# A triangle's last 128-column block as three fp32r products instead of one fp32 product

### Which function is being tuned?

```python
h = _L0_tok_ref(...)      # K = 2 * einsum('chn,hnl->chl', Cc, exp(dtA * l)).real: 64 x 128 rows of 1024
h = concatenate([cls_tok, h], axis=1)                       # 64 x 129 rows of 1024
# attention part: a long causal convolution of the normalised rows
y = irfft(rfft(layernorm(h), n=2L) * rfft(K, n=2L), n=2L)[..., :L]      # L = 1024
h = h + y + D * layernorm(h)
# feed-forward part: x @ W_base.T + b, and 8 low-rank experts gated by a sparsemax
h = h + ffn(layernorm(h))
```

### What was edited?

The matmul of L483 becomes a call of `three` on `h1_hi`, `h1_lo` and the first 128 columns of `t_hi`, `t_lo`. So each of the two triangles of each tile ends in three fp32r products of 128 columns instead of one fp32 product of 128 columns. `t_first`, the copy that fills it, its semaphore `t_first_s` and TensorE's wait for it go away. The input `h1_t` is still written and read by other engines as before. The result differs from before only in rounding: low x low is left out.

```diff
-        t_first = sb("t_first", [P, P])
...
             for j in range(4 * bank, hi - 1):
                 three(pe, p_a[:, j * P:hi * P], h1_hi[:, j, :], h1_lo[:, j, :], t_hi[:, 0:(hi - j) * P], t_lo[:, 0:(hi - j) * P],
                       start and j == 4 * bank, False)
-            return pe.matmul(p_a[:, (hi - 1) * P:hi * P], h1_t[:, hi - 1, :], t_first[:, :], start=False, stop=stop)
+            return three(pe, p_a[:, (hi - 1) * P:hi * P], h1_hi[:, hi - 1, :], h1_lo[:, hi - 1, :], t_hi[:, 0:P], t_lo[:, 0:P], False, stop)
...
             pe.wait_ge(S["t_hi_s"], 1)
-            pe.wait_ge(S["t_first_s"], 1)
             pe.wait_ge(S["t_split"], 1)
...
             dve.tensor_tensor(t_lo[:, 0:6 * P], p_f[:, 0:6 * P], t_hi[:, 0:6 * P].bitcast(F32), sub).then_inc(S["t_split"], 1)
-            dve.tensor_copy(t_first[:, :], p_f[:, 0:P]).then_inc(S["t_first_s"], 1)
             products(1, 1)
```

More of the change, by code:

```diff
@@ L197, in build @@
                  "s4_re s4_d s4_sq s4_v s4_sum s4_at s4_b s4_k s4_kt s4_ktc cum_in cum_mm cum_done "
-                 "t_rev t_hi_s t_first_s t_split t_sum_s t_sum_hi_s t_sum_done lb_hi_s lb_done "
+                 "t_rev t_hi_s t_split t_sum_s t_sum_hi_s t_sum_done lb_hi_s lb_done "
                  "w_mean w_cent cls_s h2_tr cum_blk w_tr w_hi_s w_lo_s ar_mean ar_cent ar_hi_s ar_done size_rest rest_done "
```

### What does the profiler show before the change?

How to read it: one execution, slowest core, us unless ns; L and a number is a source line. 1 busy time by engine, 2 the same in 40 slices (tenths; PEclk the granted TensorE clock), 3 DMA queues, 4 the chain that set the end, 5 groups by cost and what they waited for, 6 DMA issues and landing times.

```text
span 1456.2 us, 26138 instructions
## 1 busy us (share of the span) xinstructions
PE 1423.7 (98%) x8495; PEld 1379.7 (95%) x8495; DVE 1058.8 (73%) x2400; ACT 975.3 (67%) x963; POOL 1088.3 (75%) x1276
## 2 busy tenths in 40 slices
PE   3999999999999999999999999999999999999998
PEld 3799999999999999999999999999999999999998
DVE  8888777777777777777777777777777777777753
ACT  8768776667667667666766766766666676676661
POOL 5888877877777787787787778778778777877841
PEclk8999999999999999999999999999999999999999
DMA  6123333333333323333333333333333333333331
GB/s 228 34 58 78 80 94 76 79 79 76 79 79 82 81 71 92 77 77 81 76 79 79 79 80 75 90 79 74 84 76 79 79 77 79 78 90 79 63 83 44
DMA packets 286905, 117.43 MB, mean 81 GB/s; under 512 B 267865, under 2 KB 276578, under 8 KB 286882
## 3 DMA queue, kind: packets, MB, share of 16 engines
q1 hardware_dynamic: 286882, 117.14, 33.0%
HBM read 16.71 MB, written 33.82 MB: 35 GB/s over the span
## 4 chain that ended last, share of the span: by engine, by line
PE 94%; DVE 3%; POOL 2%; DMA 1%; issue 0%; ACT 0%; DVEq 0%; POOLq 0%; ACTq 0%
PE p_f L459 21%; PE p_f L460 21%; PE p_f L461 20%; PE p_a L459 7%; PE p_a L460 7%; PE p_a L461 7%; PE p_b L459 3%; PE p_b L461 3%; PE p_b L460 3%; PE p_a L483 2%; DVE h_halves L336 1%; PE p_b L634 0%; DVE h_t L332 0%; POOL h_bias L1005 0%; DMA h<-kpad 0%
## 5 line engine op out<-in xcount | busy, mean ns | idle before, releaser
L459 PE MATMUL p_f<-wa_hi,h_hi 128*128 128x386 f32 (+1 forms) x1560 | 536.5, 344 | 2.1 <-issue 2.1
L460 PE MATMUL p_f<-wa_lo,h_hi 128*128 128x386 f32 (+1 forms) x1560 | 530.6, 340 | 0.0
L461 PE MATMUL p_f<-wa_hi,h_lo 128*128 128x386 f32 (+1 forms) x1560 | 529.8, 340 | 0.0
L459 PEld LDWEIGHTS p_f<-wa_hi,h_hi 128*128 128x128 f32 x1560 | 295.3, 189 | 8.0 <-issue 2.5
L460 PEld LDWEIGHTS p_f<-wa_lo,h_hi 128*128 128x128 f32 x1560 | 295.1, 189 | 3.0
L461 PEld LDWEIGHTS p_f<-wa_hi,h_lo 128*128 128x128 f32 x1560 | 294.2, 189 | 0.0
L1205 DVE BATCH_NORM_STATS2 st<-h 128x6 f32<-128x512 f32 x260 | 167.3, 685 | 119.1 <-ACT h L789 112.3
L811 ACT ACTIVATE h_t<-h 128x2048 uint16<-128x2048 uint16 x63 | 120.5, 1912 | 155.9 <-DVE h L1273 155.9
L935 POOL TENSOR_TENSOR g_a<-g_a,g_b 128x1024 f32<-128x1024 f32 x64 | 154.4, 2412 | 55.1 <-DVE g_b L1220 55.1
L954 POOL TENSOR_TENSOR h_lo<-h_t,h_hi 128x1024 fp32r<-128x1024 f32 x65 | 156.3, 2405 | 13.6 <-ACT h_hi L838 13.6
L789 ACT ACTIVATE h<-h_turned 128x2048 uint16<-128x2048 uint16 x64 | 163.3, 2552 | 0.0
(11 more groups left out here) (220 smaller groups left out, 3132.9 us busy)
## 6 DMA issues: line engine op xcount, KB each, us to landing
out<-res SPq DMA_DIRECT2D x129, 256.0 KB, 3.0
x_in<-in_x SPq DMA_DIRECT2D x64, 128.0 KB, 2.1
early<-in_w_base SPq DMA_DIRECT2D x4, 512.0 KB, 10.3
h_bias<-in_w_base SPq DMA_DIRECT2D x2, 512.0 KB, 6.9
res<-in_w_base SPq DMA_DIRECT2D x2, 512.0 KB, 8.8
h_turned<-h_halves SPq DMA_TRANSPOSE x64, 3.7
h_turned<-h_t SPq DMA_TRANSPOSE x63, 3.7
biases<-in_biases SPq DMA_DIRECT2D x1, 552.0 KB, 12.3
```

Of the source, the lines that this page charges most:

```text
L459: pe.matmul(o, x_hi, y_hi, start=start, stop=False)
L460: pe.matmul(o, x_hi, y_lo, start=False, stop=False)
L461: return pe.matmul(o, x_lo, y_hi, start=False, stop=stop)
```

### How fast was the old version?

| | us |
|---|---|
| median of 3 runs (1456.29 to 1456.47) | 1456.38 |
| the profiled execution's own time | 1458.05 |
| its span | 1456.2 |
| TensorE matmuls busy | 1423.7 (98%) |
| TensorE weight loads busy | 1379.7 (95%) |
| VectorE, ScalarE, GpSimd busy | 1058.8, 975.3, 1088.3 |
| mean granted clock of TensorE (1 = 2.4 GHz) | 0.992 |

### What was expected?

TensorE, gapless in the steady part, was taken as the bound; 130 products dearer by 0.120 us add 15.6 us to the profiled 1458.05, and less 1.67 to the median this gives 1472.0 us, range 1467.5 to 1475.5.

### Did it help?

Change in run time: +0.99%.

The changed kernel takes 1471.84 us at the median (1470.05 to 1471.97, 4 runs) against 1456.43 us: 15.4 us more, a ratio of 1.0099 with a 95% interval of 1.0087 to 1.0112. Forecast were 1472.0 us in a range from 1467.5 to 1475.5, slower with a chance of 0.87. The profiled execution took 1471.76 us with a span of 1470.0; the span grew by 13.8 us. Why these two differences, 15.4 and 13.8, are not the same is the subject of the last experiments.

What follows compares the result with a forecast made beforehand.

Steps and rivals of the forecast that it cites:

- What bounds the kernel: Whole span: TensorE, busy 98%, without gaps in the steady steps, so its added time reaches the end undiminished.
- What the change removes: Line 483, last block of each triangle: 130 fp32 products at 0.225 us each, nearly all weight loads.
- What it adds: Same blocks: three fp32r slots of 0.115 us, 0.345 a product; 0.120 dearer, 15.6 us over 130 (12.9 to 17.3).
- The sign set for it: In the changed blocks: starts 0.108 to 0.12 us apart, block 0.58 for 0.46 us, step 21.68 for 21.44.
- the 16-column product of the setup: Line 526, fp32 with full weights: slot 0.216 us at half clock, so 0.108 us a load at 2.4 GHz.
- The sum: Whole kernel: profiled execution 1458.05 plus 15.6 is 1473.65; less 1.67 to the median, 1472.0 us.
- The small parts and who could be late: Setup copy counted 0 (bounds -0.3 and 0), moved buffers 0; TensorE's other step waits have 1.8 us or more room.
- Nothing of it is absorbed: Steps of TensorE: nothing is added to the 15.6 us and none of it disappears in waits.
- (a): Short fp32r products bound by columns, not loads: slot 0.062 us, -4.9 us, 1451.5 us; chance 0.08.
- (b): Short fp32r products with partly hidden load: slot 0.085 us at the midpoint, +3.9 us, 1460.3 us; chance 0.06.
- (c): Short fp32r streams run at plain fp32 rate: 0.225 us each, +58.5 us, 1514.9 us; chance 0.02.
- (d): Lengthening absorbed by idle time of PE in the steps: 1456.4 us; chance 0.02.

Runs made afterwards that it cites:

- the last experiments: Seven unread fp32r products fill TensorE's last-step wait: kernel before 1456.59 us, changed kernel 1469.99 us, changed kernel with the setup copy kept 1470.22 us.
- half the change: Against the kernel before, only the second triangle of each tile gets the three fp32r products; 1463.62 us, ratio 1.0048.
- the run with 192 columns: Kernel before with 192 instead of 128 moving columns in the plain fp32 product; 1469.63 us, ratio 1.0080.
- the filled kernels: Kernel before and changed kernel, each with seven unread 512-column fp32r products in TensorE's 1.8 us wait of the last step; 1456.59 and 1469.99 us.
- the 64-column run: Changed kernel with 64 instead of 128 moving columns in the three short fp32r products; 1471.13 us, ratio 1.0098 to the kernel before.

### Why the prediction came out as it did

**What bounds the kernel**: right. PE is without gaps before and after, half the change gives half the cost, and nobody else became late.

**What the change removes**, 0.225 us a block: 0.005 high, it is 0.220 by the steps, and its reason, two weight loads, holds (64 columns cost the same). One thing was not in it: at 128 columns the fp32 product's stream is about as long as its loads, which only the run with 192 columns showed.

**What it adds**: mechanism right, size a little off. I took a slot of 0.115 us, between the fp32 load's 0.108 and the 256-column slot's 0.1194, "a little above the middle, as it is an fp32r stream". It is 0.110, near the lower end. The fp32r type adds next to nothing to the load, and the 0.1194 was no witness for it. So a block got dearer by 0.110 us and not 0.120, and the term of 15.6 us is 14.3 by the steps of the steady part, inside its bounds of 12.9 to 17.3. The sign set for it, three starts 0.108 to 0.12 us apart, was not met as written (0.06, 0.11, 0.11); the distance over the block, 0.57 for the forecast's 0.58, was, and so was the step, 21.66 for 21.68. The witness that counted was the 16-column product of the setup: it had load without stream, which is what a short product is.

**The sum**: the medians moved by 15.4, next to the forecast's 15.6, but for a reason that is not in it. The forecast went from the profiled execution to the median by subtracting 1.67 us, as if that were a fixed distance. It is the fall of the clock in the last step, which some executions have and some don't: the median of before is from those without, the median of after from those with. Like compared with like (1470.05 with 1456.4, the two spans, or the filled kernels), the change costs 13.4 to 13.8 us. So the term was about 1.8 us too large (1.3 us for the price of the block, the rest in the first steps), the step from execution to median was 1.7 us that didn't hold, and the two errors cancelled. That the forecast met the median to 0.2 us is luck; without the second error it would have been some 2 us off, still inside its range.

**The small parts and who could be late**: the copy is worth 0 to 0.3 us as bounded. In the step, the waits with 1.8 us and more of room kept it. "Nothing of it is absorbed" holds for the steady part alone: in the first four steps, where PE is not yet without waits, 0.3 to 0.5 us was.

**The rivals**: (a), bound by columns, falls with the 64-column run, and its own number, 0.06 us, turned up where its condition was made true, with half the weights. (b), a partly hidden load, falls: its slot of 0.085 us was not found, the rows have 0.110 for full 128 x 128 loads of this type. (c), fp32's rate for short fp32r streams, falls at 64, 128 and 192 columns. (d), absorbed, falls with the step, 21.660 for 21.440 us.

The 81 ns a matmul that the Trainium skill, "TensorE: Matmul & The Clock Gate", Back-to-back issue gap, has for a sustained stream with 128 columns gave an estimate of 1458.7 us; the measured slot of 0.110 us decides, and that estimate is 13 us off the median (11 us, lower heap with lower heap).

### What carries over to other kernels?

In a dense stream like this one, price a short matmul by the larger of its stream and the weight load that runs beside it, the load of the next one, and look for the record with the fewest moving columns to read the load by itself. Splitting one fp32 product into three fp32r ones trades two loads for three: with 128 x 128 weights it lost 0.110 us a product at 128 columns and breaks even near 192, where both forms cost 0.33 us. Above that, by the two slopes (1.7 ns a column against three times 0.44), the three should grow more slowly; that is an estimate, and no run here has tried the fp32 form there. And when runs of one kernel fall in two heaps, find out what parts them before a difference of medians is read to the last microsecond.

### What was not expected of the hardware?

The granted clock fell to its lower level behind an idle time of only 1.80 us in some executions (six of nine traces) and not in others, at a cost of 1.5 us in the traces. Of 41 runs of the kernel before 22 lay in the upper heap, of the 21 runs of three kernels with that idle time filled none.

Inside a block of short products neither the starts of the records (0.06, 0.11, 0.11 us apart) nor their ends (0.06, 0.11, 0.12, and the record behind 0.05 us late) give the slot of 0.110; the sum over the block with the record behind it does.
